# Mix and transposes in TensorE tiles of 32 rows, mix weights without zero padding, late mixes by pairs

**Trace summary.** The page is one execution under the profiler, slowest core; times in us unless marked ns, Lnnn a source line. Parts: engine busy times, 40 slices in busy tenths (PEclk is TensorE's granted clock), DMA queues, the critical chain, the costliest instruction groups (busy, mean ns, idle before and its releaser), DMA issues.

```text
span 2383.0 us, 98933 instructions
## 1 busy us (share of the span) xinstructions
PE 2338.4 (98%) x40250; PEld 1383.5 (58%) x40250; DVE 2157.5 (91%) x2078; ACT 1730.6 (73%) x2603; POOL 1110.9 (47%) x538
## 2 busy tenths in 40 slices
PE   6979999999999999999999999999999999999999
PEld 2545565655566556556655565665656556566554
DVE  4969999999999999999999999999999999999983
ACT  2757777777777777777777777777777777777762
POOL 7878818175380826538083562808447181000000
PEclk8989999999999999999999999999999999999999
DMA  5123222131222313223221322223132221212103
GB/s 184 46 71 99 66 80 74 35 112 46 83 76 67 81 39 103 56 76 81 67 72 49 99 59 74 71 70 80 48 98 55 79 74 40 87 29 69 38 15 89
DMA packets 236606, 169.20 MB, mean 71 GB/s; under 512 B 86305, under 2 KB 217889, under 8 KB 235425
## 3 DMA queue, kind: packets, MB, share of 16 engines
q1 hardware_dynamic: 219298, 128.51, 17.9%
q0 software_dynamic: 16896, 34.64, 5.8%
HBM read 115.88 MB, written 47.19 MB: 68 GB/s over the span
## 4 chain that ended last, share of the span: by engine, by line
PE 95%; POOL 3%; issue 1%; DMA 1%; DVE 0%; ACT 0%; SPq 0%; POOLq 0%; ACTq 0%; DVEq 0%
PE raw L753 74%; PE scores L765 10%; PE raw L731 5%; POOL x_b L413 3%; PE raw L720 1%; PE raw L861 1%; PE raw L825 1%; PE raw L857 1%; PE raw L816 0%; PE raw L866 0%; DMA high<-in_r_gnn_feature 0%; PE raw L721 0%; PE scores L731 0%; PE scores L773 0%; PE raw L811 0%
## 5 line engine op out<-in xcount | busy, mean ns | idle before, releaser
L753 PE MATMUL raw<-products,attn_wt 128*32 128x264 f32 x32768 | 1853.0, 387 | 8.6 <-DVE products L591 4.6
L753 PEld LDWEIGHTS raw<-products,attn_wt 128*32 128x32 f32 x32768 | 1066.8, 110 | 771.5 <-issue 11.1
L413 POOL DMA_INDIRECT x_b<-in_tbl,ids_sb x528 | 1104.9, 2093 | 865.0 <-DMA ids_sb<-in_ids 705.7
L591 DVE TENSOR_TENSOR products<-xt 128x2112 f32 (+1 forms) x512 | 1204.9, 2353 | 12.1 <-issue 7.2
L457 ACT ACTIVATE high<-raw,g_shift,g_size 128x528 f32<-128x528 f32 x1024 | 810.5, 792 | 287.9 <-PE raw L753 274.1
L457 ACT ACTIVATE low<-raw,bias 128x528 f32<-128x528 f32 x1024 | 717.6, 701 | 246.2 <-PE raw L753 242.5
L609 DVE SCALAR_TENSOR_TENSOR high<-low,g_low,high 128x528 f32<-128x528 f32 x1024 | 750.5, 766 | 106.8 <-ACT high L457 105.0
L765 PE MATMUL scores<-high,sign_col 128*32 128x264 f32 x4096 | 256.1, 391 | 1.9 <-DVE high L609 1.9
L765 PEld LDWEIGHTS scores<-high,sign_col 128*32 128x32 f32 x4096 | 120.8, 110 | 85.4 <-issue 7.3
L731 PEld LDWEIGHTS raw<-w_rows,x_mix 64*128 64x128 f32 x1968 | 119.4, 187 | 53.9 <-ACT low L457 28.5
L731 PE MATMUL raw<-w_rows,x_mix 64*128 64x64 f32 x1968 | 136.4, 278 | 0.0
(11 more groups left out here) (59 smaller groups left out, 289.2 us busy)
## 6 DMA issues: line engine op xcount, KB each, us to landing
x_mix<-x_scratch SPq DMA_DIRECT2D x128, 256.0 KB
x_turn<-x_scratch SPq DMA_DIRECT2D x120, 256.0 KB
x_scratch<-x_b SPq DMA_DIRECT2D x32, 896.0 KB, 5.0
x_b<-in_tbl,ids_sb POOLq DMA_INDIRECT x528, 2.5
weights_scratch<-folded SPq DMA_DIRECT2D x16, 512.0 KB, 4.6
w_rows<-weights_scratch SPq DMA_DIRECT2D x64, 128.0 KB
x_scratch<-x_b SPq DMA_DIRECT2D x16, 256.0 KB, 6.0
layer_scratch<-xt SPq DMA_DIRECT2D x1, 3072.0 KB, 8.8
```

What stands on the lines that cost most here:

```text
L413: pool.indirect_dma_start(x_b[:, f, :], None, tables[f], bass.IndirectOffsetOnAxis(ap=ids_sb[:, f:f + 1], axis=0)).then_inc(gathered[part] ...
L591: dve.tensor_tensor(products[parity][:].rearrange("p (q s i) -> p q s i", q=Q, i=F), left, right, ALU.mult).then_inc(products_ready, 1)
L753: last = pe.matmul(raw[UNITS * q:UNITS * (q + 1), at_ring + c, 0:HALF], attn_wt[:, UNITS * w:UNITS * (w + 1)], products[j][:, at:at + HALF ...
```

**Timings so far.**

| | before |
|---|---|
| time, median of 3 runs | 2381.94 us (2381.39 to 2383.88) |
| the profiled execution, its own time | 2384.79 us |
| its span in the trace | 2383.0 us |
| granted TensorE clock, mean | 0.994 |
| TensorE matmul busy (PE) | 2338.4 us, 98% of the span |
| TensorE weight load busy (PEld) | 1383.5 us, 58% |
| VectorE busy (DVE) | 2157.5 us, 91% |
| ScalarE busy (ACT) | 1730.6 us, 73% |
| GpSimd busy (POOL) | 1110.9 us, 47% |

**Task.**

```python
row, col = np.triu_indices(33, k=1)
inner = x[:, row] * x[:, col]                                  # (2048, 528, 128)
fm = relu(einsum('bpd,ad->bpa', inner, attn_W) + attn_b)
scores = einsum('ba,bpa->bp', gnn_feature, fm)
attn = softmax(scores, axis=1)
attn_output = einsum('bp,bpd->bd', attn, inner) * 100.0        # the "mix"
z = concatenate([gnn_feature, attn_output], axis=1)
h = concatenate([z, r_gnn_feature], axis=1)
h = maximum(h @ W_top1 + b_top1, 0); h = maximum(h @ W_top2 + b_top2, 0)
y = h @ W_top3
```

**Modification.** The guests move from 64-row tiles to 32-row tiles, one batch item each. The mix weights lose their zero half, and with it the memset that made it. Each of the four items of a step has its own bank: the mix takes columns 0 to 127 of banks 0 to 3, the transposes columns 128 to 255, the last field's transpose (still 64 rows) columns 256 on of bank 0. Since both guests share the banks, the mix begins one eviction later, ScalarE copies the mix only after the transposes, and the second wave behind the guests waits for both copies. The late mixes sit in two banks of `raw` and the two of `scores`, a pair of mixes side by side, and VectorE scales each in two halves.

```diff
--- before.py
+++ after.py
@@ -64,14 +64,14 @@
 HALVES = 2
 WAVES = PAIRED * HALVES
 HIGH_STEPS = 3 * R // 2
-ROWS = P // 2
-PER_ROWS = Q // 2
+ROWS = P // Q
+TURN_COL = R * ROWS
+LAST_COL = 2 * R * ROWS
 SLOTS = 2 * PAIRED
 SUM_BEHIND = 2
 RING = 3
 GUESTS_AT = R // 2
-MIX_SLOT = GUESTS_AT * WAVES % RING
-TURN_SLOT = (GUESTS_AT * WAVES + 1) % RING
+RING_SHIFT = -GUESTS_AT * WAVES % RING
 assert (R * WAVES + 2) % RING == 0
 PARTS = [(0, 14), (14, 28), (28, 32), (32, 33)]
 H1, H2 = 512, 256
@@ -105,21 +105,29 @@
 assert sum(MIXES_AFTER.values()) == MIX_BEHIND
 
 
+FIRST_LATE = ALL_CHUNKS - MIX_BEHIND
+
+
 def late_mixes(n):
 
-    first = ALL_CHUNKS - MIX_BEHIND + sum(MIXES_AFTER.get(bank, 0) for bank in TOWER[:n])
+    first = FIRST_LATE + sum(MIXES_AFTER.get(bank, 0) for bank in TOWER[:n])
     return range(first, first + MIXES_AFTER.get(TOWER[n], 0))
 
 
 def wave_slot(j, w):
 
     i = WAVES * j + w
-    return (i + 2 * (j >= GUESTS_AT)) % RING
+    return (i + 2 * (j >= GUESTS_AT) + RING_SHIFT) % RING
 
 
 def high_slot(k, j):
 
     return R // 2 * k + j if j < R // 2 else R // 2 + j
+
+
+def late_col(n, u):
+
+    return (u - late_mixes(n)[0]) * R * FM
 
 
 def positive(engine, semaphore, count):
@@ -219,7 +227,6 @@
 
         constants = sem("constants")
         skewed_zeroed = sem("skewed_zeroed")
-        w_rows_zeroed = sem("w_rows_zeroed")
         start_in = sem("start_in")
         weights_in = sem("weights_in")
         onehot_made = sem("onehot_made")
@@ -262,23 +269,15 @@
         mix_ready = sem("mix_ready")
         mix_copied = sem("mix_copied")
         mix_scaled = sem("mix_scaled")
+        late_scaled = sem("late_scaled")
         ao_ready = sem("ao_ready")
         tower_ready = sem("tower_ready")
         l1_summed = sem("l1_summed")
         tower_taken = sem("tower_taken")
         y_stored = sem("y_stored")
 
-        def by_row(banks, first):
-
-            return banks[:, first:first + 2, :].rearrange("p h (a x) -> p (h a) x", a=PER_ROWS)[:, :, 0:R * FM]
-
-        def by_pair(banks, bank, r):
-
-            return banks[:, bank, :].rearrange("p (a x) -> p a x", a=PER_ROWS)[:, :, FM * r:FM * (r + 1)]
-
-        def late_home(u):
-
-            return (scores, 0) if u % 2 else (raw, 4)
+        LATE_BANKS = [(raw, 4), (raw, 5), (scores, 0), (scores, 1)]
+        guests = raw[:, 0:Q, :]
 
         skew_write = skewed[:, 0:F * (FX + 1)].rearrange("p (i w) -> p w i", w=FX + 1)
         skew_read = skewed[:, 0:F * FX].rearrange("p (i w) -> p i w", w=FX)
@@ -332,8 +331,7 @@
                 positive(sp, mix_ready, 2 + CHUNKS * max(t - 1, 0) if type(t) is int else 2 + CHUNKS * (t - 1))
 
                 for q in range(Q):
-                    at = FM * (q % PER_ROWS)
-                    sp.dma_start(w_rows[FM * q:FM * (q + 1), parity, :, at:at + FM],
+                    sp.dma_start(w_rows[FM * q:FM * (q + 1), parity],
                                  w_dram[bass.ds(t, 1)].rearrange("one (rc q) i k -> q i (one rc) k", q=Q)[q]
                                  ).then_inc(w_loaded, 16)
 
@@ -381,7 +379,6 @@
                     if mixes[1]:
                         load_mix(n + 2 - MIX_BEHIND, t - 1, k, k)
                 if type(t) is int and t == 1:
-                    sp.wait_ge(w_rows_zeroed, 1)
                     sp.wait_ge(l1_stored, 2 * 16)
                 if type(t) is not int or t > 0:
                     turn_weights(t - 1, 1 - parity)
@@ -425,7 +422,6 @@
             pool.memset(skewed[:], 0.0).then_inc(skewed_zeroed, 1)
             for k in range(2):
                 pool.memset(x_turn_last[k][:], 0.0).then_inc(last_zeroed, 1)
-            pool.memset(w_rows[:], 0.0).then_inc(w_rows_zeroed, 1)
             pool.wait_ge(fields_turned, len(FIELD_GROUPS))
             with pool.Fori(1, TILES) as t:
                 for part, (lo, hi) in enumerate(PARTS):
@@ -459,11 +455,13 @@
                         bias=g_shift[:, at] if half else bias[:, HALVES * pair:HALVES * pair + 1],
                         scale=g_size[:, at] if half else 1.0).then_inc(hidden_ready, 1)
 
-            def copy_mix(u, k):
+            def copy_mix(u, k, after_turn):
 
                 act.wait_ge(ao_ready, u + 1)
                 act.wait_ge(mix_ready, u + 3)
-                act.activation(mixed[k][:].rearrange("p q r f -> p q (r f)"), by_row(raw, 2 * MIX_SLOT), ACT.Copy
+                if after_turn is not None:
+                    act.wait_ge(turned, after_turn + 1)
+                act.activation(mixed[k][:].rearrange("p q r f -> p q (r f)"), guests[:, :, 0:R * FM], ACT.Copy
                                ).then_inc(mix_copied, 1)
 
             def exp(t):
@@ -484,8 +482,8 @@
                     positive(act, mix_scaled, v - 2 * CHUNKS + 1)
                 act.wait_ge(turned, v + 1)
                 at = chunk_of_xt(parity, c)
-                fields = by_row(raw, 2 * TURN_SLOT).rearrange("p q (r f) -> p q r f", f=FM)
-                last = raw[:, 2 * TURN_SLOT, R * FM:R * FM + Q * R]
+                fields = guests[:, :, TURN_COL:TURN_COL + R * FM].rearrange("p q (r f) -> p q r f", f=FM)
+                last = guests[:, 0, LAST_COL:LAST_COL + Q * R]
                 act.activation(at[:, :, :, F:FX], fields[:, :, :, 0:SHIFTS], ACT.Copy)
                 act.activation(at[:, :, :, FM], last.rearrange("p (r q) -> p q r", q=Q), ACT.Copy)
                 act.activation(at[:, :, :, 0:FM], fields, ACT.Copy).then_inc(kept, 1)
@@ -497,7 +495,7 @@
                     for j in range(R):
                         if j == GUESTS_AT:
                             if mixes:
-                                copy_mix(n - MIX_BEHIND, k)
+                                copy_mix(n - MIX_BEHIND, k, to[0] if turns else None)
                             if turns:
                                 keep_turned(*to, again=mixes)
                         if softmax and k == 1 and j == 0:
@@ -634,18 +632,23 @@
                                          scalar=inv_sum100[:, 0:1], in1=folded[:, 0:SHIFTS, FM - SHIFTS:FM],
                                          op0=ALU.mult, op1=ALU.add).then_inc(folded_ready, 1)
 
-            def finish_mix(u, t, parity, c, k, bank=None):
-
-                if bank is None:
-                    dve.wait_ge(mix_copied, u + 1)
-                    made = mixed[k][:]
-                else:
-                    dve.wait_ge(mix_ready, u + 3)
-                    dve.wait_ge(ao_ready, u + 1)
-                    made = by_row(*bank).rearrange("p q (r f) -> p q r f", f=FM)
+            def finish_mix(u, t, parity, c, k, late=None):
+
                 right = xt[:, parity].rearrange("p (c r q) f -> p c q r f", q=Q, r=R)[:, bass.ds(c, 1)].rearrange(
                     "p one q r f -> p (one q) r f")[:, :, :, 1:F]
-                dve.tensor_tensor(mixed[k][:], made, right, ALU.mult).then_inc(mix_scaled, 1)
+                if late is not None:
+                    dve.wait_ge(mix_ready, late_mixes(late)[-1] + 3)
+                    dve.wait_ge(ao_ready, u + 1)
+                    for part, banks in enumerate((raw[:, 4:6, :], scores[:])):
+                        these = slice(part * Q // 2, (part + 1) * Q // 2)
+                        at = late_col(late, u)
+                        made = banks[:, :, at:at + R * FM].rearrange("p q (r f) -> p q r f", f=FM)
+                        dve.tensor_tensor(mixed[k][:, these], made, right[:, these], ALU.mult
+                                          ).then_inc(late_scaled if part == 0 else mix_scaled, 1)
+                    dve.wait_ge(late_scaled, u - FIRST_LATE + 1)
+                else:
+                    dve.wait_ge(mix_copied, u + 1)
+                    dve.tensor_tensor(mixed[k][:], mixed[k][:], right, ALU.mult).then_inc(mix_scaled, 1)
                 dve.wait_ge(mix_scaled, u + 1)
                 out = ao[:, bass.ds(t * TILE + Q * R * c, 1)]
                 out = bass.AP(out.tensor, out.offset, [out.ap[0], [1, Q], [Q, R]])
@@ -695,7 +698,7 @@
                 if n == L1 - 1:
                     fold(TILES - 1)
                 for u in late_mixes(n):
-                    finish_mix(u, u // CHUNKS, u // CHUNKS % 2, u % CHUNKS, u % 2, bank=late_home(u))
+                    finish_mix(u, u // CHUNKS, u // CHUNKS % 2, u % CHUNKS, u % 2, late=n)
 
         @block.tensor
         def _(pe):
@@ -715,20 +718,20 @@
                 evicted(R * n + GUESTS_AT - 1, WAVES - 2)
                 pe.sem_inc(turns_begun, 1)
                 for r in range(R):
-                    for h in range(2):
-                        rows = slice(ROWS * h, ROWS * (h + 1))
-                        pe.transpose(by_pair(raw, 2 * TURN_SLOT + h, r), x_turn[k][rows, r, :], ident[rows, rows])
-                pe.transpose(raw[:, 2 * TURN_SLOT, R * FM:R * FM + ROWS], x_turn_last[k][:], ident[0:ROWS, 0:ROWS]
+                    for q in range(Q):
+                        rows, at = slice(ROWS * q, ROWS * (q + 1)), TURN_COL + FM * r
```

(25 more changed lines are left out.)

**Effect.** New time over old: 1.0144, so slower.

The change made the kernel slower: 2416.01 us (median of 4 runs, 2414.52 to 2416.52) against 2382.91 us (4 runs), a ratio of 1.0144 with a 95% interval of 1.0132 to 1.0156, or about 33 us. The profiled execution took 2415.66 us, its span is 2413.7 us, its mean granted clock 0.989 against 0.994.

The account below looks back on a forecast made before the run. The prediction took TensorE to bound the main loop, with 95% of the chain of waits. +0.15 us, less about 0.05 for a shorter mix, times 120 chunks gave +12 us: 2393 us, range 2360 to 2425.

Parts of the forecast that it names:

- a longer turn in each chunk: The guests' turn on TensorE, mix to scores: +0.15 us, less about 0.05 for a slightly shorter mix; slower had chance 0.50.
- The sum: TensorE's main loop: +0.15 us, less about 0.05, times 120 chunks, giving +12 us.
- the list of what the change moves: Terms weighed: mix, transposes, array shape switch and two waits per chunk, and late mixes in the tail.
- The mix stays as it is: Guests' mix on TensorE: each row group still loads 8 times 128 columns at 117 ns a record, staying near 0.94 us.
- the price of 104 ns for a load of 128 columns: Mix loads: 188 ns for 128 columns against 110 for 32; 78 ns for 96 columns make 104 for 128.
- The strongest way to the other side: Mix: 32 columns fewer save 26 ns a record, 0.21 us a chunk; about 2357 us with the switch hidden; faster 0.27.
- Transposes: Guests' transposes per chunk, sixteen instead of eight: 0.5 us at the present pitch, 0.25 four side by side; 0.3 taken.
- One more change of array shape: Between transposes and scores: the last transpose keeps 64 rows, adding one array shape switch inside the turn, about +0.1 us.
- The later mix and the earlier wait for the kept turn: Per chunk: waiting for one more eviction, and earlier for the kept turn, hide behind the scores' 1.99 us.
- Late mixes by pairs: Tail of the kernel: doing the late mixes in pairs changes it by 1 to 2 us either way.

**Why the prediction was wrong.**

The prediction was 2393 us, a loss of about 12 us through a longer turn in each chunk. The kernel took 2416 us against 2383. The direction was right, but by luck: the cause named was not the cause, and the size was about a third of the real one. (The sum as written, 2382 + 12, gives 2394.)

**The main cause.** TensorE's loop over pairs of tiles is closed by a branch that is taken five times. In the changed kernel TensorE waits for instructions at each (3.9 to 4.7 us idle), and from about the end of each wait the granted clock is halved for 3.4 or 6.8 us. These five chunks take 23.5 to 25.2 us instead of 17.5, together 33.2 us, where the whole loss is 33 us. The change brought this about by its number of instructions, some 390 more ahead of the loop and 752 more in its body, which shifts the loop against the blocks of 256 instructions in which the program is fetched. With the loop's head put at place 32 of such a block, and everything else of the change kept, the changed kernel lost these stalls and took 2386.3 us; with the head at place 140 five came back (2407.8 us). The kernel before took 2379.5 us on the same chip; of the 7 us between them 6.5 are one stall at a branch that placing the head adds ahead of the loop. The kernel before, with its 64-row tiles and shorter body, got five such stalls from place 140 alone (2402.3 us) and none at place 24 (2380.1 us). So neither the shape of the tiles nor the length of the body as such is behind it. That the wait is one for instructions is seen in the instruction queue: in every stall the loop's first instruction comes 2.4 to 2.6 us after the start of the next packet. The Trainium skill, in "Runtime: NRT & Kernel Launch", section "Instruction fetch mechanics", says that instructions come in 16 KiB blocks and that a taken branch to a block that isn't at hand forces a fetch before execution goes on; the traces agree, with packets of 16384 bytes and 4.95 us from branch to next instruction where a packet is missing, 0.48 us where it isn't.

**The step that failed: the list of what the change moves.** The sum went over busy work per chunk and held no term for the instruction stream. It forecast +0.1 us per chunk, evenly spread; the loss was next to nothing in nearly all chunks and 6.0 to 7.7 us in five of them. A row that pointed there was on the page before: idle time with "issue" as its releaser, and an instruction queue with 327 packets, which says that the program is streamed in while it runs. The prediction used neither.

**The mix stays as it is, because the loads of 128 columns fill its time: the forecast held, the reason isn't shown.** The argument was that each row group still loads 128 columns eight times, so that half the rows and half the moving columns buy nothing. A load took 186 ns with 32 rows against 187 with 64, and the mix 0.91 us against 0.94. The Trainium skill, "TensorE: Matmul & The Clock Gate", section "Step-by-step: what each phase is for", says that a load's time goes with its columns and not its rows; these two numbers agree. But the price of 104 ns for a load of 128 columns doesn't fit the transposes. They load the same 32 rows by 128 columns, and each row group starts four of them in 0.25 us, one every 62 ns, where the mix starts one every 112 ns. Nor is a load's duration the same at 128 columns: it is 141 ns with 128 rows and 157 ns in the transposes. So the runs show that halving rows and moving columns together leaves the pace of a row group at one record every 112 ns. What sets this pace stays open, as no run changed the width of the weights. The strongest way to the other side, 26 ns saved per record by fewer moving columns, would have been 0.21 us a chunk; 0.03 us came.

**Transposes: mis-sized.** Forecast 0.3 us for sixteen instead of eight, measured 0.25 us, as before. Four row groups side by side hid the doubling completely: sixteen starts in 249 ns are one every 15.6 ns, where eight came every 31 ns.

**One more change of array shape, +0.1 us: wrong.** It rested on a misreading. The buffer of the last field's transpose is sized by the constant that the change halves, so this transpose became a 32-row one too, and the step from it to the scores is 0.15 us in both kernels. With that term gone, nothing of the forecast +12 us is left in the chunk.

**The later mix and the earlier wait for the kept turn hide behind the scores: held, nearly.** Before, every mix starts 0.32 us after the last wave's last matmul. After, half of them still do and the others start up to 0.57 us after it, 0.37 us in the mean over all; about half of this delay of 0.05 us is won back, as the mix is 0.03 us shorter. From the first mix to the last wave it took 2067.7 us before and 2076.0 us in the changed kernel with the loop's head at place 32, of which 6.5 us are a stall at the loop's entry. What the change itself costs there is thus about 1.8 us in 2068, less than 0.1%.

**Late mixes by pairs, 1 to 2 us either way: less than that.** From the last wave to the last matmul it is 65.3 to 65.6 us in three traces with 64-row tiles and 65.2 us in the three with 32-row tiles: a gain of 0.1 to 0.4 us.

**What to carry to other kernels.**

A change to a large unrolled loop also changes where its head and its closing branch fall in the instruction blocks. When a kernel gets slower by a few microseconds per pass while most chunks have not changed, look at the distance from chunk to chunk, find the passes that stick out, and compare the time from the branch to the first instruction behind it. Before comparing two versions, put each loop where it doesn't stall: the same head slot isn't enough, since the branch moves with the length of the body. Here place alone was worth 21.5 and 22.2 us, more than anything else that the change did. And a halved contraction and fewer moving columns may buy nothing: here 32-row tiles without the zero columns took the mix from 0.94 to 0.91 us.

**What the hardware showed beyond that.**

A gap of 3.9 us on TensorE costs more than itself: the five stalls of the changed kernel have 21.4 us of idle time and cost 33.2 us, the rest being mostly the spells at 1.2 GHz, three of 3.4 us and two of 6.8 us. At the five gaps of 3.0 to 3.3 us in the kernel before with the loop's head at place 140 the clock fell three times. The Trainium skill, "TensorE: Matmul & The Clock Gate", Part 1, has these two levels and says that idleness brings the lower one; the trace of the changed kernel agrees, with a granted clock of 1.00 before a gap of 3.94 us and 0.50 soon after it.

What stays open is why a closing branch near the end of its block (places 219 and 227 of 256) finds the loop's first block at hand and one at place 71 or 87 doesn't, and whether the head's own place has a part in it. All six kernels announce the branch by a hint at the top of the loop body, so the hint alone doesn't prevent the stall. The traces show only the timing of the packets, and no place of the branch between 87 and 203 was tried.
